# One layer of a retention language model on eight cores: constants made on the chip, a smaller rotation table, and the head variance as two fp32r products

## The chip, the cores and the metric

The kernel runs on all 8 cores of one Trainium2 chip. Each core works on one row of the batch of its own; the cores exchange nothing, but they load their data at the same time. The metric is the device time in microseconds (us) of the slowest of the eight cores, as a median of several executions. Engines are called by their short names: PE (matrix products), PEld (its weight loads), DVE, ACT, POOL, and SP, whose queue issues most transfers.

## The reference

The input is x, 8 rows of 1024 token numbers. For each row, with D = 256, 8 heads of 32, all in fp32:

```
h   = concat(token_table[x], category_table[x])             # 1024 x 256
xn  = layernorm(h)
Q,K = xpos(xn @ W_Q), xpos(xn @ W_K, downscale)             # rotation of pairs, per position
V   = xn @ W_V ;  G = silu(xn @ W_G)
S   = (Q @ K^T) * gamma_h^(n-m) for n >= m, else 0          # per head
Y   = S @ V
Yn  = (Y - mean(Y)) / sqrt(var(Y) + eps) * gn_w + gn_b      # over the 32 numbers of a head
h   = h + (G * Yn) @ W_O
h   = h + int8_product(layernorm(h), rhs)                   # rows and columns quantised by their absmax
```

The change touches the rotation tables of `xpos`, the mask n >= m, the identity used for transposes, and `var(Y)`.

## The kernel before

A core's 1024 positions are 8 tiles of 128 rows (`TILES`), numbered t = 0 to 7. For each tile the steps run: `gather` (POOL issues an indirect transfer), `stats1`/`aggregate1` (DVE), `log_var1`/`rstd1` (ACT, by groups of tiles 0, 1-2, 3-4, 5-7), `shift1` (DVE), `normalise1` (ACT; tile 0 on DVE), `transpose_x` (PE, with the identity), `split_high` (ACT, rounds to fp32r) and `split_low` (DVE, the rest). An fp32 product is made of three fp32r products, high*high, high*low and low*high: `project_qk` is the first two and `project_qk_rest` the third, `project_v` and `gate_product` have all three. The weights are split in the same way: `high_weights` k on ACT and `split_weights` k on DVE for the thirds Q, K and V (k = 0, 1, 2), `high_weights 3` and POOL's `split_gate` for W_G. V's weights are first centred over a head by `centre_v` on DVE, so that Y has mean 0 over a head and its variance is the mean of its squares.

`rotate` t (DVE) multiplies Q and K by a cosine table and, with the halves of each pair swapped, by a sine table; `add_rotated` t (POOL) adds the two. `transpose_qk` t (PE) and `copy_qk` t (ACT) turn the result. `update` t (PE) makes K^T V, `add_state` t (DVE) sums it. `scores` t (PE) are copied and masked: the first two heads of each group by `copy_scores` (ACT) and `mask_scores` (POOL), the others by `copy_masked` (DVE, times a causal matrix). `recall` t and `retain` t (PE) make Y from the state and from the scores. Then `square_y` t (ACT), `variance` t (PE: an fp32 product of the 128x128 matrix `head_mean`, which averages over each head, with the 128x256 squares), `log_variance` and `y_rstd` (ACT), `scale_y` and `gate_y` (DVE), `output` t (PE), `residual`, `row_maximum`, `row_scale`, `row_inverse` (DVE), `quantise` (ACT), `transpose_q` (PE), `copy_q` (ACT), `ffn` (PE), `dequantise` (DVE), `add_mean` and `add_result` (POOL, DVE for tiles 6 and 7) and `store` (SP). Tile 7 does its variance in two halves (`variance_by_group`).

Every engine does its steps in a fixed order written out by hand in `ORDER`, and waits on semaphores: an engine whose next step isn't ready does nothing else meanwhile. The buffers of most steps are rings of 3 tiles. `warm_up` steps are products of zeros that fill PE's time; 14 stand ahead of the order and 12 in it.

SP issues the loads in this order: ids; Q and K weights (256 KB each); identity (64 KB); when the Q weights are in, the rotation table of tile 0 (384 KB for one tile: 128 partitions x 768 numbers); when the K weights are in, the V weights; then table 1, the gate weights, causal matrix, head matrix and gn; table 2-3 after gather 5; the output and rhs weights after gather 7; table 4-7 after `rotated` reaches 2.

```python
            for k in range(2):
                sp.dma_start(w_sb[:, :, W_CUTS[k]], w_qkv[:, :, W_CUTS[k]]).then_inc(loaded_w[k], 16)
...
            def variance(t):
                after(loaded_late, 16 * LATE_LOADS)
                bank_s_read(2)
                pe.wait_ge(y2_done, t + 1)
                pe.matmul(ps_var, head_mean[:, :], y2[:, t % RING, :], start=True, stop=True).then_inc(var_done, 1)
```

Of the kernel before, what the change touches and what calls it, by code (L numbers as in the profile page):

```python
# [8 lines left out]
P = 128  # L9
# [20 lines left out]
GATHERS_FIRST = 8  # L30
RING = 3
QK_RING = 4
WARM_UP = 14
# [12 lines left out]
ACC_WITH_V = (1, 3, 5, 7,)  # L46
UNSHIFTED = sum(all(t in NORMALISE_ON_DVE for t in range(*g)) for g in GROUPS1)
# [5 lines left out]
        warm_up 0  warm_up 1  warm_up 2  warm_up 3  warm_up 4  transpose_x 0  warm_up 5  warm_up 6  warm_up 7  # L53
        project_qk 0  project_qk_rest 0  warm_up 100  warm_up 101  transpose_x 1  warm_up 102  warm_up 103
        project_qk 1  transpose_x 2  project_qk_rest 1  transpose_qk 0  project_qk 2  project_qk_rest 2  project_v 0
        transpose_x 3  gate_product 0  update 0  project_v 1  project_qk 3  transpose_x 4  gate_product 1
        transpose_qk 1  project_qk_rest 3  transpose_x 5  gate_product 2  project_v 2  transpose_x 6  gate_product 3
        project_qk 4  gate_product 4  transpose_qk 2  transpose_x 7  project_qk_rest 4  gate_product 5  project_v 3
        gate_product 6  project_qk 5  gate_product 7  project_qk_rest 5  transpose_qk 3  update 1  scores 0
        transpose_qk 4  project_qk 6  scores 1  retain 0  update 2  project_qk_rest 6  project_v 4  variance 0  # L60
        recall 1  update 3  retain 1  scores 2  project_qk 7  variance 1  transpose_qk 5  recall 2  update 4
        retain 2  scores 3  project_qk_rest 7  transpose_qk 6  project_v 5  variance 2  recall 3  update 5  retain 3
        scores 4  output 0  project_v 6  variance 3  recall 4  retain 4  project_v 7  variance 4  output 1  scores 5
        transpose_qk 7  recall 5  scores 6  update 6  retain 5  output 2  variance 5  recall 6  retain 6  scores 7
        output 3  transpose_q 0  variance 6  output 4  recall 7  retain 7  return_rhs 0  variance_by_group 14
        transpose_q 1  variance_by_group 15  ffn 0  output 5  transpose_q 2  ffn 1  transpose_q 3  output 6
        transpose_q 4  ffn 2  output 7  transpose_q 5  ffn 3  ffn 4  transpose_q 6  ffn 5  ffn 6  transpose_q 7
        ffn 7""",
    "vector": """
        stats1 0  aggregate1 0  split_weights 0  normalise1 0  split_weights 1  stats1 1  stats1 2  aggregate1 1  # L70
        aggregate1 2  split_low 0  shift1 1  stats1 3  rotate 0  split_low 1  centre_v 0  aggregate1 3  stats1 4
        split_low 2  aggregate1 4  split_weights 2  shift1 2  stats1 5  stats1 6  stats1 7  aggregate1 5
        aggregate1 6  aggregate1 7  rotate 1  shift1 3  split_low 3  split_low 4  rotate 2  split_low 5  centre_o 0
        add_state 0  split_low 6  rotate 3  split_low 7  rotate 4  quantise_rhs 0  rotate 5  copy_masked 0
        add_state 1  copy_masked 1  add_state 2  rotate 6  add_state 3  copy_masked 2  scale_y 0  copy_masked 3
# [50 lines left out]
def build(nc, ids, table, rot_t, w_qkv, w_g, w_o, gn, rhs, ident_d, mean_d, causal_d, out):  # L126
    with ExitStack() as ctx:
# [104 lines left out]

        loaded_ids = sem("loaded_ids")
        loaded_w = [sem(f"loaded_w{k}") for k in range(3)]
        loaded_ident = sem("loaded_ident")
# [860 lines left out]
```

## Time and profile before

| | |
|---|---|
| three runs, slowest core | 85.02, 85.55, 87.89 us, median 85.55 |
| the profiled execution | 84.94 us, of which 82.9 us are the span of its slowest core (core 1) |
| spans of the eight cores | 80.8 to 82.9 us |
| busy on core 1 | PE 70.8 us (85%), DVE 54.7, ACT 49.2, POOL 35.1 |
| moved by the transfers | 7.14 MB, of which 5.97 MB read from HBM by the hardware queue |

The profile is that of one execution, on its slowest core unless a core is named. A span runs from the first to the last instruction of a core. Busy times of different engines overlap; what counts is which engine's work ends last in each stretch.

### The profile page before, as it was taken

The numbers are of one execution on the slowest core, as the hardware profiler recorded it, in microseconds if no ns is written. First come the engines' busy times: TensorE is split into PE (matmuls) and PEld (weight loads), VectorE is DVE, ScalarE is ACT, GpSimd is POOL, SyncE is SP. The second block draws the span as 40 slices with busy tenths as digits, with TensorE's granted clock in tenths as the row PEclk, the third lists the DMA queues.
The fourth block names the chain that finished last, engine by engine and source line by source line (L and its number), as shares of the span: only waits on it lengthen the run. The fifth ranks groups of instructions, "written<-read, shape, count | busy, mean of one in ns | idle before, by whom it ended". The sixth has DMA issues, their size and how long they took to land.

```text
span 82.9 us, 2167 instructions; the slowest of 8 cores (80.8 to 82.9 us)
## 1 busy us (share of the span) xinstructions
PE 70.8 (85%) x812; PEld 56.7 (68%) x812; DVE 54.7 (66%) x155; ACT 49.2 (59%) x133; POOL 35.1 (42%) x42
## 2 busy tenths in 40 slices
PE   4998181999699999999999999999999998896510
PEld 4997151886489999987877686867776767665200
DVE  1000915999956878976466062977897689889990
ACT  6023212636899656458846467575679598998700
POOL 0187785055160706604734030314349562526730
PEclk9999999999999999999999999999999999999995
DMA  0698897987707950000000000000000000011333
GB/s 2 86 229 138 166 283 209 339 130 291 242 7 196 362 209 4 0 8 0 0 4 8 0 0 0 8 0 0 8 0 8 0 0 0 0 63 67 126 136 118
DMA packets 4217, 7.14 MB, mean 86 GB/s; under 512 B 752, under 2 KB 3184, under 8 KB 4080
## 3 DMA queue, kind: packets, MB, share of 16 engines
q1 hardware_dynamic: 3824, 5.97, 25.0%
q0 software_dynamic: 384, 1.05, 5.3%
q8 instruction: 6, 0.10, 0.4%
q14 instruction: 3, 0.02, 0.1%
HBM read 5.97 MB, written 1.05 MB: 85 GB/s over the span
## 4 chain that ended last, share of the span: by engine, by line
PE 60%; DMA 11%; DVE 11%; ACT 6%; issue 5%; POOL 3%; DVEq 0%
PE bank_o L810 9%; DMA h<-in_table,ids_sb 8%; PE bank_s L713 7%; PE bank_s L758 6%; PE bank_y L782 5%; PE bank_y L770 5%; PE bank_qk L698 5%; PE bank_s L724 5%; PE bank_qkt L736 4%; PE bank_s L800 4%; DMA ids_sb<-in_ids 3%; PE bank_qk L703 3%; POOL h L372 3%; PE bank_s L728 2%; PE bank_o L746 2%
## 5 line engine op out<-in xcount | busy, mean ns | idle before, releaser
L385 POOL TENSOR_TENSOR qk_rot<-rot_cos,rot_sin 128x512 f32<-128x512 f32 x8 | 10.3, 1282 | 14.6 <-DVE rot_sin L507 14.6
L390 POOL TENSOR_SCALAR_AFFINE_SELECT sT<-sT 128x512 f32<-128x512 f32 x8 | 5.1, 634 | 16.0 <-ACT sT L923 16.0
L372 POOL DMA_INDIRECT h<-in_table,ids_sb x8 | 8.2, 1020 | 5.1 <-DMA ids_sb<-in_ids 3.3
L844 PE MATMUL bank_qkt<-zeros 128*128 128x128 f32 x52 | 8.9, 340 | 1.1 <-DVE zeros L622 1.1
L475 DVE BATCH_NORM_STATS2 stats_sb<-h 128x6 f32<-128x256 f32 x8 | 3.2, 415 | 9.4 <-DMA h<-in_table,ids_sb 9.4
L844 PEld LDWEIGHTS bank_qkt<-zeros 128*128 128x128 f32 x52 | 8.6, 252 | 1.2 <-DVE zeros L622 1.1
L514 DVE TENSOR_TENSOR sT<-bank_s,causal 128x512 f32<-128x512 f32 x8 | 5.5, 689 | 5.3 <-PE bank_s L758 5.1
L810 PE MATMUL bank_o<-wo_sb,zT 128*128 128x257 f32 x32 | 8.8, 396 | 0.1
L810 PEld LDWEIGHTS bank_o<-wo_sb,zT 128*128 128x128 f32 x32 | 5.5, 190 | 1.7 <-DVE h2c L577 0.7
L416 POOL TENSOR_TENSOR res<-deq,h 128x256 f32<-128x256 f32 x6 | 4.3, 732 | 5.3 <-DVE deq L614 5.3
L923 ACT COPY sT<-bank_s 128x512 f32<-128x512 f32 x8 | 4.7, 586 | 2.4 <-PE bank_s L758 2.4
L703 PE MATMUL bank_qk<-w_hi,xT_lo 128*128 128x512 f32 x12 | 4.2, 432 | 2.1 <-issue 2.1
L401 POOL TENSOR_SCALAR h<-h2c 128x256 f32<-128x256 f32 x6 | 5.5, 920 | 1.1 <-DVE h2c L577 1.1
L758 PE MATMUL bank_s<-qkT 32*128 32x128 f32 x128 | 5.8, 296 | 0.0
L683 PE MATMUL bank_s<-ident,xhat 128*128 128x128 f32 x16 | 3.2, 283 | 2.8 <-DVE xhat L491 2.0
L758 PEld LDWEIGHTS bank_s<-qkT 32*128 32x128 f32 x128 | 4.3, 185 | 1.7 <-issue 1.7
L928 ACT ACTIVATE gates<-bank_s 128x256 f32<-128x256 f32 x8 | 3.1, 383 | 3.7 <-PE bank_s L728 3.7
L496 DVE TENSOR_TENSOR xT_lo<-bank_s,xT_hi 128x256 fp32r<-128x256 f32 x8 | 3.3, 417 | 2.9 <-ACT xT_hi L909 2.9
L782 PE MATMUL bank_y<-sT,v_sb 128*32 128x128 f32 x128 | 5.1, 276 | 0.0
L913 ACT COPY v_sb<-bank_s 128x256 f32<-128x256 f32 x8 | 3.0, 369 | 3.5 <-PE bank_s L713 3.5
L918 ACT COPY qkT<-bank_qkt 128x512 f32<-128x512 f32 x8 | 4.7, 588 | 0.5 <-PE bank_qkt L736 0.5
L736 PE MATMUL bank_qkt<-ident,qk_rot 128*128 128x128 f32 x32 | 4.9, 276 | 0.0
(107 smaller groups left out, 186.4 us busy)
## 6 DMA issues: line engine op xcount, KB each, us to landing
rot_sb<-in_rot_t SPq DMA_DIRECT2D x1, 1536.0 KB, 9.0
out<-res SPq DMA_DIRECT2D x8, 128.0 KB, 1.8
w_sb<-in_w_qkv SPq DMA_DIRECT2D x3, 256.0 KB, 4.3
rot_sb<-in_rot_t SPq DMA_DIRECT2D x2, 384.0 KB
rot_sb<-in_rot_t SPq DMA_DIRECT2D x1, 768.0 KB, 6.3
wg_sb<-in_w_g SPq DMA_DIRECT2D x1, 256.0 KB, 4.4
wo_sb<-in_w_o SPq DMA_DIRECT2D x1, 256.0 KB, 4.9
rhs_sb<-in_rhs SPq DMA_DIRECT2D x1, 256.0 KB, 4.9
```

Of the source, the lines that this page charges most:

```text
L372: pool.indirect_dma_start(h0[:, t, 0:D], None, table, bass.IndirectOffsetOnAxis(ap=ids_sb[:, t:t + 1], axis=0))\
L385: nc.gpsimd.tensor_tensor(qk_rot[:, t % QK_RING, :], rot_cos[:, t % RING, :], rot_sin[:, t % RING, :], ALU.add).then_inc(rot_added, 1)
L390: nc.gpsimd.affine_select(out=sT[:, t % RING, 0:2, :, :], in_=sT[:, t % RING, 0:2, :, :], compare_op=ALU.is_ge, fill=0.0, base=0, pattern= ...
L401: nc.gpsimd.tensor_scalar(h2[:, t, :], h2c[:, t, 0:D], h2c[:, t, D:], None, ALU.add)\
L514: nc.vector.tensor_tensor(sT[:, t % RING, 2:4, :, :], ps_s[:, 2:4, :].rearrange("p h (g n) -> p h g n", n=P), causal[:, :].unsqueeze(1).un ...
L703: ins = pe.matmul(qk_bank(t), xT_lo[:, t, k, :], w_hi[:, k, QK_CUT], start=False, stop=(k == KC - 1))
L713: ins = pe.matmul(ps_v, x[:, t, k, :], w[:, k, V_CUT], start=(n + k == 0), stop=(n == 2 and k == KC - 1))
L736: ins = pe.transpose(bank_qkt[:, m, :], qk_rot[:, t % QK_RING, m * P:m * P + P], ident[:, :])
L758: ins = pe.matmul(ps_s[:, h, g * P:g * P + P], qkT[rows, t % QK_RING, HG + g, :], qkT[rows, t % QK_RING, g, :], start=True, stop=True)
L782: ins = pe.matmul(ps_y(t)[rows, g * P:g * P + P], v_sb[:, t, g * P + h * HD:g * P + h * HD + HD], sT[:, t % RING, h, g, :], start=t + g == ...
L810: ins = pe.matmul(ps_out, zT[:, t % RING, k, :], wo_sb[:, k, :], start=(k == 0), stop=(k == KC - 1))
L844: pe.matmul(bank_qkt[:, 0, :], zeros[:, :], zeros[:, :], start=True, stop=True)
```

## The change

It does these things:

- The identity and the causal matrix are no longer loaded: POOL makes each with a memset and an affine select, ahead of its first gather. `head_mean` is made by DVE with five memsets and one copy to fp32r, after the zeros and eps columns. `transpose_x 0` waits for `constants` in place of `loaded_ident`.
- The sine table is stored once for the two halves of a pair, without sign; the rotation table is 2 x 256 in place of 3 x 256 numbers per position (3.0 MB becomes 2.0 MB). `add_rotated` becomes two POOL instructions, a subtraction for the first halves and an addition for the second, each on 128x256.
- `variance` of tiles 0 to 6 waits for two new POOL steps, `high_y2` (copy of the squares to fp32r) and `low_y2` (squares minus the high part), and does two fp32r products in place of one fp32 product. Tile 7 keeps the fp32 product.
- SP's order: Q weights; when they are in, K weights, table 0 and V weights at once; after table 0, table 1, gate weights and gn. The waits for the K and V weights on SP go.
- `project_qk` waits for the low part of the weights only ahead of its second pair of products.
- The orders of PE, DVE, ACT and POOL are written anew, and 31 warm-ups take the place of 26: 23 stand ahead of `transpose_x 0` in place of 19. `GATHERS_FIRST` becomes 99; it equals the number of no gather in either kernel.

```diff
-WARM_UP = 14
+WARM_UP = 16
+SPLIT_SQUARES = (0, 1, 2, 3, 4, 5, 6,)
...
+        warm_up 0  warm_up 1  warm_up 2  warm_up 3  warm_up 4  warm_up 5  warm_up 6  transpose_x 0  warm_up 7
+        warm_up 8  warm_up 9  warm_up 100  project_qk 0  project_qk_rest 0  warm_up 101  warm_up 102  transpose_x 1
+        warm_up 103  warm_up 104  project_qk 1  transpose_x 2  project_qk_rest 1  project_qk 2  project_v 0
+        project_qk_rest 2  gate_product 0  project_v 1  transpose_x 3  update 0  transpose_qk 0  project_qk 3
...
+        gate_product 6  project_v 3  gate_product 7  project_qk 6  scores 0  transpose_qk 4  project_qk_rest 6
+        project_v 4  update 2  retain 0  scores 1  update 3  recall 1  scores 2  retain 1  transpose_qk 5
+        variance 0  project_qk 7  project_qk_rest 7  scores 3  recall 2  retain 2  update 4  variance 1  project_v 5
+        transpose_qk 6  output 0  variance 2  recall 3  retain 3  update 5  scores 4  transpose_qk 7  recall 4
+        project_v 6  variance 3  retain 4  update 6  scores 5  output 1  project_v 7  variance 4  recall 5  retain 5
+        scores 6  output 2  recall 6  retain 6  transpose_q 0  variance 5  output 3  scores 7  output 4
+        transpose_q 1  variance 6  recall 7  retain 7  return_rhs 0  variance_by_group 14  transpose_q 2
...
+        split_weights 0  stats1 0  aggregate1 0  normalise1 0  stats1 1  aggregate1 1  split_weights 1  stats1 2
+        aggregate1 2  split_low 0  shift1 1  centre_v 0  split_low 1  rotate 0  split_weights 2  stats1 3  stats1 4
+        aggregate1 3  split_low 2  aggregate1 4  stats1 5  stats1 6  aggregate1 5  shift1 2  stats1 7  aggregate1 6
...
+        gather 0  gather 1  gather 2  gather 3  gather 4  gather 5  gather 6  gather 7  split_gate 0  add_rotated 0
+        double_means 0  add_rotated 1  add_rotated 2  add_rotated 3  add_rotated 4  add_rotated 5  mask_scores 0
+        high_y2 0  mask_scores 1  low_y2 0  add_rotated 6  high_y2 1  mask_scores 2  low_y2 1  mask_scores 3
+        high_y2 2  low_y2 2  add_rotated 7  high_y2 3  low_y2 3  mask_scores 4  add_mean 0  high_y2 4  low_y2 4
+        mask_scores 5  add_mean 1  high_y2 5  mask_scores 6  low_y2 5  high_y2 6  low_y2 6  mask_scores 7
+        add_mean 2  add_mean 3  add_mean 4  add_mean 5  add_result 0  add_result 1  add_result 2  add_result 3
...
+            load_w(0)
             sp.wait_ge(loaded_w[0], 16)
+            load_w(1)
             load_rot(0)
-            sp.wait_ge(loaded_w[1], 16)
-            sp.dma_start(w_sb[:, :, W_CUTS[2]], w_qkv[:, :, W_CUTS[2]]).then_inc(loaded_w[2], 16)
+            load_w(2)
             sp.wait_ge(loaded_rot[0], 16)
             load_rot(1)
-            sp.wait_ge(loaded_w[2], 16)
             sp.dma_start(wg_sb[:, :, :], w_g).then_inc(loaded_g, 16)
-            for dst, src in ((causal[:, :], causal_d), (head_mean[:, :], mean_d), (gn_sb[:, :], gn)):
-                sp.dma_start(dst, src).then_inc(loaded_late, 16)
+            sp.dma_start(gn_sb[:, :], gn).then_inc(loaded_late, 16)
...
-                nc.gpsimd.tensor_tensor(qk_rot[:, t % QK_RING, :], rot_cos[:, t % RING, :], rot_sin[:, t % RING, :],
-                                        ALU.add).then_inc(rot_added, 1)
+                for s, op in enumerate((ALU.subtract, ALU.add)):
+                    ins = nc.gpsimd.tensor_tensor(split_pairs(qk_rot[:, t % QK_RING, :])[:, :, s, :],
+                                                  split_pairs(rot_cos[:, t % RING, :])[:, :, s, :],
+                                                  split_pairs(rot_sin[:, t % RING, :])[:, :, s, :], op)
+                ins.then_inc(rot_added, 1)
...
+            def high_y2(t):
+                after(y2_done, t + 1)
+                after(var_done, t - RING + 1)
+                nc.gpsimd.tensor_copy(y2_hi[:, t % RING, :], y2[:, t % RING, :]).then_inc(y2_high, 1)
+
+            def low_y2(t):
+                after(y2_high, among(SPLIT_SQUARES, t))
+                nc.gpsimd.tensor_tensor(y2_lo[:, t % RING, :], y2[:, t % RING, :], y2_hi[:, t % RING, :].bitcast(F32),
+                                        ALU.subtract).then_inc(y2_low, 1)
...
+            def constant(n, made, fill, compare):
+                nc.gpsimd.memset(made[:, :], 1.0 - fill).then_inc(constants, 1)
+                pool.wait_ge(constants, n + 1)
+                nc.gpsimd.affine_select(out=made[:, :], in_=made[:, :], compare_op=compare, fill=fill, base=0,
+                                        pattern=[[1, P]], channel_multiplier=-1).then_inc(constants, 1)
+
+            constant(0, ident, 1.0, ALU.not_equal)
+            constant(2, causal, 0.0, ALU.is_ge)
...
             def project_qk(t):
-                after(low_w, 2)
+                after(high_w, 2)
...
             def variance(t):
-                after(loaded_late, 16 * LATE_LOADS)
+                after(mean_made, 2 + HPG)
                 bank_s_read(2)
+                if t in SPLIT_SQUARES:
+                    pe.wait_ge(y2_low, among(SPLIT_SQUARES, t))
+                    pe.matmul(ps_var, head_mean_r[:, :], y2_hi[:, t % RING, :], start=True, stop=False)
+                    pe.matmul(ps_var, head_mean_r[:, :], y2_lo[:, t % RING, :], start=False, stop=True).then_inc(var_done, 1)
+                    return
```

## Rows read from the trace of the kernel before

**Rows 1.** Cores: span and mean granted clock, cores 0 and 1.

```profile
core 0: 80.8 us, clock 0.983
core 1: 82.9 us, clock 0.989
```

**Rows 2.** Timelines, cores 0 and 1: start, duration (us) of transpose_x 3.

```profile
19.74 0.44 PE L683 MATMUL bank_s<-ident,xhat 128*128 128x128 f32 x2 [0.73 <-ACT xhat L904]
...
21.78 0.44 PE L683 MATMUL bank_s<-ident,xhat 128*128 128x128 f32 x2 [0.82 <-ACT xhat L904]
```

**Rows 3.** Busy by stretch, core 1: length, PE, PEld, DVE, ACT, POOL, clock, transfers.

```profile
3.00:13.00 10.00, 7.13 (x43) 6.38 (x42) 2.64 (x6) 2.10 (x5) 7.35 (x8) 1.00 0.91 194
...
42.00:66.00 24.00, 24.00 (x421) 17.83 (x419) 15.48 (x45) 15.63 (x41) 9.07 (x11) 1.00 0.01 3
```

**Rows 4.** The chain that ended last, core 1, up to 22 us.

```profile
6.42 6.85 DMA h<-in_table,ids_sb
...
20.06 1.04 DVE shift_sb L485
```

**Rows 5.** The same chain, 53 to 65 us, a tile's products.

```profile
53.59 0.71 PE bank_s L713 x6
54.30 0.43 PE bank_s L800 x2
...
60.56 0.26 PE bank_o L746 x16
...
61.26 1.06 PE bank_o L810 x4
...
63.90 0.66 PE bank_s L758 x16
```

**Rows 6.** Groups of instructions by shape: busy us, mean ns, then idle before.

```profile
L385 POOL TENSOR_TENSOR qk_rot<-rot_cos,rot_sin 128x512 f32<-128x512 f32 x8 | 10.3, 1282 | 14.6 <-DVE rot_sin L507 14.6
...
L401 POOL TENSOR_SCALAR h<-h2c 128x256 f32<-128x256 f32 x6 | 5.5, 920 | 1.1 <-DVE h2c L577 1.1
L390 POOL TENSOR_SCALAR_AFFINE_SELECT sT<-sT 128x512 f32<-128x512 f32 x8 | 5.1, 634 | 16.0 <-ACT sT L923 16.0
...
L416 POOL TENSOR_TENSOR res<-deq,h 128x256 f32<-128x256 f32 x6 | 4.3, 732 | 5.3 <-DVE deq L614 5.3
...
L934 ACT ACTIVATE y<-bank_y 128x256 f32<-128x256 f32 x7 | 2.7, 381 | 1.7 <-PE bank_y L782 1.5
```

**Rows 7.** Timeline of core 1, 19 to 24 us, POOL and DVE.

```profile
19.67 1.40 POOL L378 TENSOR_TENSOR wg_lo<-wg_sb,wg_hi 128x512 fp32r<-128x512 f32 x1 [1.88 <-ACT wg_hi L878]
...
20.06 1.03 DVE L485 SCALAR_TENSOR_TENSOR shift_sb<-mv,rstd_sb 128x2 f32<-128x2 f32 x1
...
23.40 0.15 DVE L485 SCALAR_TENSOR_TENSOR shift_sb<-mv,rstd_sb 128x3 f32<-128x3 f32 x1
```

**Rows 8.** Issues of transfers: KB each, median us from issue to landing.

```profile
out<-res SPq DMA_DIRECT2D x8, 128.0 KB, 1.8
w_sb<-in_w_qkv SPq DMA_DIRECT2D x3, 256.0 KB, 4.3
...
ident<-in_ident SPq DMA_DIRECT2D x1, 64.0 KB
```

**Rows 9.** DVE's timeline, rotate 0 on core 2, stats1 1 and 2 on core 3.

```profile
14.58 0.69 DVE L506 TENSOR_TENSOR rot_cos<-bank_qk,rot_sb 128x512 f32<-128x512 f32 x1 [1.17 <-PE bank_qk L703]
...
9.96 0.84 DVE L475 BATCH_NORM_STATS2 stats_sb<-h 128x6 f32<-128x256 f32 x2
```

**Rows 10.** Timeline of core 1, 1 to 15 us, warm-ups, first gather, project_qk_rest 0.

```profile
1.11 6.87 PE L844 MATMUL bank_qkt<-zeros 128*128 128x128 f32 x38 [1.11 <-DVE zeros L622]
...
3.77 1.17 POOL L372 DMA_INDIRECT h<-in_table,ids_sb  x1 [3.26 <-DMA ids_sb<-in_ids]
...
14.29 0.73 PE L703 MATMUL bank_qk<-w_hi,xT_lo 128*128 128x512 f32 x2 [2.13 <-issue]
```

**Rows 11.** The chain again, core 1, 70 us: copy_q on ACT.

```profile
70.45 0.27 ACT qT L1014
```

More of the change, by code:

```diff
@@ L52 @@
     "tensor": """
[L53 to L67, printed above, removed]
@@ new lines @@
+        warm_up 8  warm_up 9  warm_up 100  project_qk 0  project_qk_rest 0  warm_up 101  warm_up 102  transpose_x 1
+        warm_up 103  warm_up 104  project_qk 1  transpose_x 2  project_qk_rest 1  project_qk 2  project_v 0
+        project_qk_rest 2  gate_product 0  project_v 1  transpose_x 3  update 0  transpose_qk 0  project_qk 3
+        transpose_x 4  project_qk_rest 3  gate_product 1  transpose_qk 1  project_qk 4  transpose_x 5
+        gate_product 2  project_qk_rest 4  transpose_x 6  update 1  gate_product 3  project_v 2  transpose_x 7
@@ new lines @@
+        transpose_qk 2  gate_product 4  project_qk 5  gate_product 5  project_qk_rest 5  transpose_qk 3
+        gate_product 6  project_v 3  gate_product 7  project_qk 6  scores 0  transpose_qk 4  project_qk_rest 6
+        project_v 4  update 2  retain 0  scores 1  update 3  recall 1  scores 2  retain 1  transpose_qk 5
+        variance 0  project_qk 7  project_qk_rest 7  scores 3  recall 2  retain 2  update 4  variance 1  project_v 5
+        transpose_qk 6  output 0  variance 2  recall 3  retain 3  update 5  scores 4  transpose_qk 7  recall 4
@@ L123, in group_of, with build @@
     return next(k for k, (first, end) in enumerate(groups) if first <= t < end)
-def build(nc, ids, table, rot_t, w_qkv, w_g, w_o, gn, rhs, ident_d, mean_d, causal_d, out):
+def build(nc, ids, table, rot_t, w_qkv, w_g, w_o, gn, rhs, out):
     with ExitStack() as ctx:
@@ L625, in _ @@
             marks["eps"] = n[0]
+            nc.vector.memset(head_mean[:, :], 0.0).then_inc(mean_made, 1)
+            dve.wait_ge(mean_made, 1)
+            for h in range(HPG):
+                rows = slice(h * HD, h * HD + HD)
+                nc.vector.memset(head_mean[rows, rows], 1.0 / HD).then_inc(mean_made, 1)
+            dve.wait_ge(mean_made, 1 + HPG)
+            nc.vector.tensor_copy(head_mean_r[:, :], head_mean[:, :]).then_inc(mean_made, 1)
             steps = {"centre_v": centre_v, "split_weights": split_weights, "centre_o": centre_o,
@@ L696, in project_qk @@
                 for n, w in enumerate((w_hi, w_lo)):
+                    if n:
+                        after(low_w, 2)
                     for k in range(KC):
```

119 lines of the change are left out of this document (57 added, 62 removed).

## The prediction

> **What bounds the kernel now.** I read the cores first, then the chain that ended last, then busy time by stretch, then the timelines of the places that the change touches.
>
> Core 1 ends last at 82.9 us, core 0 first at 80.8 [rows 1]. I looked for the point from which all cores run alike and found it at `transpose_x 3`: it starts at 19.74 on core 0 and 21.78 on core 1 [rows 2], so what follows is 80.8 - 19.74 = 61.1 us and 82.9 - 21.78 = 61.1 us. The other six cores give 61.1 to 61.4. The kernel is therefore a front of 19.7 to 21.8 us that differs from core to core, and a body of 61.1 us that doesn't. On core 1 the chain of the front goes through a gather that keeps DVE waiting until 13.3 us, and then almost wholly through DVE to `shift1 2` [rows 4]; from 3 to 13 us the transfers move 194 GB/s with 0.91 of the DMA engines' time busy, while DVE is busy 2.64 us of 10 [rows 3]. The body up to 69 us is PE's: from 42 to 66 us PE is busy 24.00 of 24.00 us, DVE 15.48, ACT 15.63 and POOL 9.07 [rows 3]. A microsecond of PE work taken out there is a microsecond gained as long as its inputs are in time; one taken from the others is worth nothing. The last 14 us are a chain through ACT, PE and DVE.
>
> **The variance.** One `variance` takes 0.43 us of the chain (a fp32 product, two records), and the six fp32r products of `project_v`, of the same 128x256 shape, take 0.71 us, 0.118 each [rows 5]. Two of them are 0.24 us, so each of tiles 0 to 6 gives 0.43 - 0.24 = 0.19 us, 1.35 us in all, if PE never waits for POOL.
>
> What POOL adds between `square_y` and `variance` is a copy and a subtraction. The subtraction of 128x256 has its row, 0.73 us [rows 6]. The copy has none on POOL: the masking pass with one input does 512 columns in 0.63 us, so half of it, some 0.35 us, is the lower end, and `add_mean`, 0.92 for 256 columns [rows 6], the upper. I take 0.45, since a copy is nearer to the masking pass in what it reads. The path is then: squares 0.38 [rows 6], copy 0.45, one masking step that may stand ahead 0.63, subtraction 0.73, and 0.1 us for each of three hand-overs (an estimate), 2.5 us; with the upper copy 3.0. Against it stands the PE work between the end of `retain` t and `variance` t in the new order, from the same rows: the shortest is tile 4, `update` 0.26 + `scores` 0.66 + `output` 1.06 + `project_v` 0.71 = 2.7 us [rows 5]; tiles 2 and 3 have 2.9 and 2.8, the others 3.1 to 4.3. So the cover is just there on the three shortest and good elsewhere. If the copy costs the upper end and ACT is one step late (0.5 us), three or four tiles lose some 0.4 us each, about 1.5 us, which would eat the gain. **Term: -1.2 us, bounds -1.35 and +0.15.**
>
> POOL's load in the 24 us grows from 9 us by about 7 x (0.45 + 0.73) = 8.3, to 17: not a bound by itself. `add_rotated` in two halves costs 2 x 0.73 against 1.28 [rows 6], +0.18 per tile; the new order gives `transpose_qk` t more PE work ahead of it than that, so I cost it at nothing; uncovered it would be 0.18 on each of 8 tiles, 1.4 us, and that belongs to the rival on POOL. DVE does the same rotation work on the same shapes.
>
> **The constants.** POOL waits 3.26 us for the ids ahead of its first gather on core 1 [rows 10] (2.2 on most others). Four instructions on 128 columns: between 0.1 each and the 0.63 of the 512-column pass, 0.4 to 2.5 us. I take 1.2 us, hidden; the upper end would push the gathers by 0.3 us on most cores. DVE's seven stand in its wait for the first gather. The 4 more warm-ups ahead of `transpose_x 0`: 19 warm-ups end at 1.11 + 6.87 = 7.98 us, the last of them at two records per 0.21 us, so 23 end at 8.8, still ahead of the 8.9 to 10.0 at which `transpose_x 0` starts now. Free.
>
> **The loads.** By the time gather 2 and the V weights land, 64 KB of identity and 128 KB of table 0 are gone: 192 KB at 194 GB/s [rows 3] is 1.0 us, if the transfers' rate is what holds them. Zero is the other end, since POOL issues a gather each 1.2 us and each has a latency of its own. Against it, the K weights now start only when the Q weights have landed. The three weight transfers took 4.3 us from issue to landing, a 128 KB store at a quiet time 1.8 [rows 8]. The Q weights alone should land at about 4.5 us (an estimate between these), the K weights 4.3 us later at 8.8, and `high_weights 1` ends at about 9.5, ahead of `split_high 0` which it now precedes. `project_qk 0` then starts about 10.5, where it starts now. Were it 1 us later still, it would not matter: PE stands idle for 2.13 us ahead of `project_qk_rest 0` at 14.29 [rows 10], which waits for `split_low 0`, queued on DVE behind gather 2. The Trainium skill (SBUF — State Buffer, "The DMA setup-cost knee") says that each transfer pays a roughly fixed 2 us that doesn't shrink with its bytes. That speaks against this part: two loads in series pay it twice, and the case in which this decides is the second rival. **Term: -0.5 us, bounds -1.0 and +0.3.**
>
> **The order of the front.** On DVE `centre_v` (1.7 us) moves ahead of `split_low 1` and `rotate 0`; `split_weights 1` moves behind `stats1 1`; `shift1 2` moves behind `stats1 5, 6` and `aggregate1 5`. I laid core 1's steps out by their present durations from the same gather-2 time, 13.29. `shift1 2` then ends at 21.2 to 21.7 instead of 21.1, and `transpose_x 3` starts 0.1 to 0.6 later; but PE has by then done `gate_product 0` and `project_v 1` (1.4 us) and not `transpose_qk 0` (0.4), 1.0 us more work than now, and has a hole of 0.5 us soon after. Sum on core 1: about 0. Other cores have holes that `centre_v` fills: DVE stands 1.17 us ahead of `rotate 0` on core 2 [rows 9]. On core 3 gathers 1 and 2 were there together, so their statistics ran back to back in 0.84 us [rows 9]; there the moved `split_weights 1` would cost 0.66 us. **Term: -0.3 us, bounds -1.0 and +0.7.**
>
> One stall of the front deserves a look. `shift1 2` took 1.03 us where the next of its kind took 0.15, and it ended at 21.09, just when POOL's `split_gate` (19.67 + 1.40 = 21.07) did [rows 7]: a DVE instruction stood still until POOL's was done. In the new order `split_gate` is early but `add_rotated 0` can stand in the same place, so I give this stall back in nothing. The Trainium skill (SBUF — State Buffer, "Who interferes with whom") states that DVE's instructions with two SBUF inputs and POOL's that read SBUF share a port pair by an exclusive lock; the trace agrees in this place (1.03 against 0.15 us). It speaks against 14 more POOL instructions in the body, and is the third rival.
>
> **The tail.** From 69 us the order is nearly the same; `copy_q 1` has gone from the ACT chain ahead of the last tile's `y_rstd` (0.27 us of the chain at 70.45 [rows 11]). Two more `add_mean` stand behind `mask_scores 7` on POOL, off the path. **Term: -0.2 us, bounds -0.4 and +0.4.**
>
> **Sum.** -1.2 - 0.5 - 0.3 - 0.2 = -2.2 us on a profiled execution of 84.94 us (82.9 of span and 2.0 around it). The median of the three runs is 0.6 us above it; I take the difference to the median: 85.55 - 2.2 = 83.35, **83.3 us**. The bounds add up to -3.75 and +1.55, if all fall together.
>
> **The rivals.** First, **POOL late for PE**: the copy near 0.9 us, or the masks behind copy and subtraction, so that PE's saving turns into waits; the variance term is 0 and the rest stands. For it: the 2.7 us of cover against 2.5 to 3.0. Against: POOL is idle for over half of the stretch. It gives 84.6. Second, **the front doesn't move**: the serial loads and gather latency give back what the bytes save; both front terms are 0, which gives 84.15; it decides if gather 2 still lands 11 to 13 us from the start. Third, **the shared lock**: DVE's `gate_y` (two SBUF inputs) is held for a POOL instruction of 0.45 or 0.73 us on most tiles; DVE has 8.5 us of slack in 24 us [rows 3], so little reaches PE; 0.15 us on each of 7 tiles gives 84.4. Fourth, on the other side, **POOL's queue becomes the bound**: `mask_scores` 1 to 7 stand behind copies and subtractions that wait for ACT's squares, `retain` waits for the masks, and the squares wait for `retain`: a loop of squares, copy, subtraction, mask, `retain`. With 0.92 for the copy, 0.73, 0.63, 0.38 and halved rotations it passes PE's 4 us per tile only if ACT is a step late in each; from there a tile costs 0.6 us, seven cost 4.2, and 83.3 + 4.2 = 87.5. Fifth, **a larger gain**: the gathers land a full microsecond earlier and `centre_v` fills holes on the slowest core as well: 82.0. That the change doesn't do what it says is excluded for the product (the shape and type decide) and possible for the bytes only in the sense of the second rival.
>
> **How the numbers follow.** Forecast 0.45; larger gain 0.13; POOL late 0.14; front unmoved 0.13; lock 0.09; queue bound 0.06. About 2% of 85.55, 1.7 us, is what a measurement of this kernel can tell from no change. The forecast's own spread, 82.6 to 84.0, lies for the most part below 83.84; with the larger gain that makes 0.55 faster. The rest of it, and rivals one to three, are within 2%: 0.40. Slower: 0.05. The range takes in the larger gain and the three middling rivals with half a microsecond of run-to-run spread: 81.8 to 85.3.
>
> **What would show it.** Right: each `variance` of tiles 0 to 6 at 0.24 us in the chain and no PE wait for POOL's low part; PE busy without a hole from 24 to 66 us; POOL's four constants over before the ids land; `transpose_x 3` to the end shorter by about 2 us (1.0 of it only because more PE work stands ahead of that point), and the gathers landing up to 1 us earlier. Wrong: PE or PEld idle ahead of `variance` with POOL as the releaser; POOL instructions much longer than 0.73 us; `retain` waiting for `mask_scores`; DVE's tiny instructions taking 0.6 to 1 us more often than now; `project_qk 0` starting after 11.5 us for want of the K weights.

## The result, and the profile after

The changed kernel takes 86.27 us (median of 4 runs, 86.10 to 90.13) where the kernel before takes 85.28 beside it (4 runs, 84.86 to 87.89). The ratio is 1.0141, 95% interval 1.0096 to 1.0186: slower by 1.4%. The forecast was 83.3, faster by 2.6%, with a range of 81.8 to 85.3. The profiled execution took 86.1 us. In some executions one die runs some per cent slower at a lower clock, whatever the kernel: the ratios leave out these and others far from the fastest, and the counts of late cores below leave out a die at a mean clock under 0.9.

The cores of the changed kernel, with the mean granted clock, to set against [rows 1]:

```profile
core 0: 82.2 us, clock 0.980
core 1: 79.8 us, clock 0.977
core 2: 81.0 us, clock 0.958
...
core 5: 84.4 us, clock 0.938
```

Core 1 is 3 us shorter than core 1 before; core 5 is 1.5 us longer than the longest before. `transpose_x 3`, the point of [rows 2], on cores 1 and 5 (start, duration):

```profile
20.69 0.38 PE L721 MATMUL bank_s<-ident,xhat 128*128 128x128 f32 x2
...
25.43 0.38 PE L721 MATMUL bank_s<-ident,xhat 128*128 128x128 f32 x2
```

From there to the end core 1 takes 79.8 - 20.69 = 59.1 us and core 5 84.4 - 25.43 = 59.0; all eight give 58.9 to 59.2, where before had 61.1 to 61.4. The body is some 2.2 us shorter everywhere, of which 1.0 is PE work now done ahead of that point. So the loss is all in the front of the slowest core, and the front is what has to be explained.

**The body.** The chain that ended last, core 5, around 57 to 61 us, which answers to [rows 5] (L842 and L843 are the two products of `variance`):

```profile
56.75 0.90 PE bank_s L753 x6
57.65 0.12 PE bank_s L842
57.76 0.11 PE bank_s L843
...
61.01 0.12 PE bank_s L842
61.13 0.12 PE bank_s L843
```

`variance` takes 0.24 us in place of 0.43, and PE waits for no POOL step there. Groups of POOL (busy, mean ns, idle before), to [rows 6]; and busy by stretch on core 5, to [rows 3] (columns length, PE, PEld, DVE, ACT, POOL, granted clock, share and GB/s of transfers):

```profile
L395 POOL TENSOR_TENSOR qk_rot<-rot_cos,rot_sin 128x256 f32<-128x256 f32 x16 | 11.5, 737 | 8.1 <-DVE rot_sin L538 8.0
...
L414 POOL CAST y_hi<-y 128x256 fp32r<-128x256 f32 x7 | 2.8, 397 | 5.2 <-ACT y L980 5.1
...
L418 POOL TENSOR_TENSOR y_lo<-y,y_hi 128x256 fp32r<-128x256 f32 x7 | 5.1, 729 | 0.3
```

```profile
3.00:13.00 10.00, 7.02 (x49) 6.64 (x48) 3.42 (x9) 1.74 (x4) 7.67 (x8) 0.98 0.84 177
12.00:20.00 8.00, 4.82 (x17) 4.13 (x18) 2.07 (x6) 1.98 (x6) 0.55 (x1) 0.57 0.81 235
...
42.00:66.00 24.00, 23.93 (x457) 19.06 (x457) 16.29 (x46) 17.37 (x44) 16.19 (x26) 1.00 0.01 3
```

The copy costs 0.397 us (0.45 taken), the subtraction 0.729 (0.73), and POOL is busy 16.19 of the 24 us (17). PE is busy 23.93 of 24.

**The front of core 5.** From 12 to 20 us PE is busy 4.82 of 8 and the granted clock is 0.57. ACT's timeline from 8 us on, and then PE's from the start (start, duration, what, and in brackets the idle time before and its releaser; `remote` stands for a releaser that the profile can't place):

```profile
8.94 0.62 ACT L921 CAST w_hi<-w_sb 128x512 fp32r<-128x512 f32 x1
14.66 0.37 ACT L955 CAST xT_hi<-bank_s 128x256 fp32r<-128x256 f32 x1 [5.10 <-remote]
```

```profile
1.10 7.59 PE L890 MATMUL bank_qkt<-zeros 128*128 128x128 f32 x46 [1.10 <-DVE zeros L653]
9.37 0.44 PE L721 MATMUL bank_s<-ident,xhat 128*128 128x128 f32 x2 [0.68 <-issue]
9.65 1.06 PE L890 MATMUL bank_qkt<-zeros 128*128 128x128 f32 x8
15.18 1.19 PE L738 MATMUL bank_qk<-w_hi,xT_hi 128*128 128x512 f32 x2 [4.47 <-ACT xT_hi L955]
16.17 1.05 PE L738 MATMUL bank_qk<-w_lo,xT_hi 128*128 128x512 f32 x2
```

ACT is free for `split_high 0` (L955) at 9.56, and both transposes of tile 0 are recorded as ended by 9.81, but it starts at 14.66. It waits for nothing but PE's signal for them, and that signal is recorded at 14.64, 4.8 us after the recorded end. PE, which needs `split_high 0` for `project_qk 0`, stands still for 4.47 us, after which its clock is at the lower level (1.2 GHz): the first pair of `project_qk 0` takes 1.19 us where an undisturbed core has 0.70. On core 7 the same wait is 1.74 us, until 11.78. Below, this is called the late signal. The kernel before has it as well, on core 3 and for the second tile (its PE records end the transposes at 12.9):

```profile
14.75 0.37 ACT L909 CAST xT_hi<-bank_s 128x256 fp32r<-128x256 f32 x1 [2.35 <-remote]
```

The other cores have a smaller trouble: `high_weights 1` now waits for the K weights and starts at 8.9 to 11.6 us (before: 6.2 to 7.0), and ACT's `split_high 0` stands behind it.

Below, a **late core** is one whose span is over 82.0 us (over 84.5 in variants of the kernel before, 83.5 in the one with fp32 variances), some 2 us above the usual core of that kernel. It is read from the span alone: whether its signal was late is known for the one profiled execution of each kernel.

### The profile page after: what moved, and what is told of

It is laid out like the page before. It is cut to its first block, busy times and chain, and to the rows that moved or that the text cites. A ratio compares the mean times of both kernels' runs of the same rounds, so it can differ in the third digit from the quotient of the medians.

```text
span 84.4 us, 2218 instructions; the slowest of 8 cores (79.8 to 84.4 us)
## 1 busy us (share of the span) xinstructions
PE 71.7 (85%) x822; PEld 59.3 (70%) x822; DVE 54.7 (65%) x161; ACT 49.3 (58%) x133; POOL 44.8 (53%) x68
## 4 chain that ended last, share of the span: by engine, by line
PE 71%; ACT 7%; another core or an unknown queue 6%; issue 5%; DMA 5%; DVE 3%; SPq 0%; DVEq 0%; ACTq 0%
PE bank_o L856 8%; PE bank_qk L738 8%; PE bank_s L753 7%; PE bank_s L798 6%; PE bank_y L822 5%; PE bank_qkt L776 5%; DMA w_sb<-in_w_qkv 5%; PE bank_s L764 5%; PE bank_y L810 5%; PE bank_qk L743 4%; PE bank_y L738 2%; PE bank_s L768 2%; PE bank_s L721 2%; PE bank_s L866 2%
## 5 line engine op out<-in xcount | busy, mean ns | idle before, releaser
L395 POOL TENSOR_TENSOR qk_rot<-rot_cos,rot_sin 128x256 f32<-128x256 f32 x16 | 11.5, 737 | 8.1 <-DVE rot_sin L538 8.0
L890 PE MATMUL bank_qkt<-zeros 128*128 128x128 f32 x62 | 10.4, 337 | 1.1 <-DVE zeros L653 1.1
L890 PEld LDWEIGHTS bank_qkt<-zeros 128*128 128x128 f32 x62 | 10.2, 254 | 1.3 <-DVE zeros L653 1.1
L955 ACT CAST xT_hi<-bank_s 128x256 fp32r<-128x256 f32 x8 | 3.0, 376 | 9.4 <-remote 5.1
L738 PE MATMUL bank_qk<-w_hi,xT_hi 128*128 128x512 f32 x12 | 4.5, 456 | 4.6 <-ACT xT_hi L955 4.5
L572 DVE SCALAR_TENSOR_TENSOR yn<-bank_y,gn_sb,y_rstd 128x128 f32<-128x128 f32 x14 | 4.2, 344 | 4.0 <-ACT y_rstd L989 2.4
L387 POOL TENSOR_TENSOR wg_lo<-wg_sb,wg_hi 128x512 fp32r<-128x512 f32 x1 | 1.3, 1293 | 9.7 <-ACT wg_hi L924 9.7
L738 PEld LDWEIGHTS bank_qk<-w_hi,xT_hi 128*128 128x128 f32 x12 | 2.0, 209 | 5.1 <-issue 4.6
L414 POOL CAST y_hi<-y 128x256 fp32r<-128x256 f32 x7 | 2.8, 397 | 5.2 <-ACT y L980 5.1
L418 POOL TENSOR_TENSOR y_lo<-y,y_hi 128x256 fp32r<-128x256 f32 x7 | 5.1, 729 | 0.3
```

The lines of the kernel that those rows point to most:

```text
L395: ins = nc.gpsimd.tensor_tensor(split_pairs(qk_rot[:, t % QK_RING, :])[:, :, s, :], split_pairs(rot_cos[:, t % RING, :])[:, :, s, :], spli ...
L418: nc.gpsimd.tensor_tensor(y2_lo[:, t % RING, :], y2[:, t % RING, :], y2_hi[:, t % RING, :].bitcast(F32), ALU.subtract).then_inc(y2_low, 1)
L738: pe.matmul(qk_bank(t), xT_hi[:, t, k, :], w[:, k, QK_CUT], start=(n + k == 0), stop=False)
L890: pe.matmul(bank_qkt[:, 0, :], zeros[:, :], zeros[:, :], start=True, stop=True)
```

## The experiments

They ran in four groups, each beside the kernel before on one chip, and each group on a chip of its own: e1 to e3, e4 to e7, e8 to e11, and e12 with e13. The medians of before in these groups were 86.02, 86.21, 85.58 and 85.87. e1, e3, e5 and e7 have a late core in every execution and no ratio; for them medians are compared.

### Two parts undone, and the K weights' order on its own

**e1_k_with_q**: the change, with the K weights issued beside the Q weights.

```diff
             load_w(0)
-            sp.wait_ge(loaded_w[0], 16)
             load_w(1)
+            sp.wait_ge(loaded_w[0], 16)
             load_rot(0)
```

> The changed kernel with one edit: the loads of the Q and the K weights are issued back to back, as in the kernel before, and the wait for the Q weights stands behind both. In the changed kernel the rounding of the K weights started at 8.9 to 11.5 us over the eight cores, against 6.2 to 7.0 before, and on five of the eight later than 10.9. Theory 1 (the K weights in series with the Q weights hold up ACT's queue, and the split of tile 0 behind them): the K weights are rounded by about 7 us again, the split of tile 0 follows its transpose at about 10, transpose_x 3 moves from a median of 22.3 to 20.5 or earlier, and the time falls by 1.5 to 2.5 us to about 84, below the kernel before. Theory 2 (the front is late because an engine's queue stands still for reasons of its own, as ACT did for 5.1 us on core 5, whatever the weights do): the front moves by under 0.5 us and the slowest core keeps a long stall, 85.5 to 86.5. Theory 3 (POOL's new steps cost the loss): no change, as the body is untouched.

Measured 86.50 (86.29 to 86.83, 8 runs). `high_weights 1` starts at 8.2 to 9.1 and no longer waits for its weights. Cores 0 to 3 take 78.2 to 80.1 us; cores 4 to 7 take 82.5 to 84.5, each with the late signal: waits of 4.79, 4.27, 3.34 and 5.11 us. ACT on core 4:

```profile
8.80 0.60 ACT L921 CAST w_hi<-w_sb 128x512 fp32r<-128x512 f32 x1
14.19 0.37 ACT L955 CAST xT_hi<-bank_s 128x256 fp32r<-128x256 f32 x1 [4.79 <-remote]
```

So the serial load isn't what sets the slowest core (theory 2). It does cost the others something: the median of the cores up to 82.0 us is 79.1 in this kernel and 80.6 in the change, though on different chips.

**e2_before_series**: the kernel before with the order of weight and table loads of the change, all else as it was.

> The kernel before with one edit: its loads of the weights in the order of the changed kernel (Q weights, identity, and when the Q weights are in, K weights, table 0 and V weights at once; no wait for the K and V weights on SP). Bytes, steps and orders of the other engines stay. Theory 1 (the serial load of the K weights): the rounding of the K weights moves from 6.2 to 7.0 to some 10 us, and because it stands ahead of the statistics' log and of the split of tile 0 in ACT's queue, the front is 1.5 to 2.5 us later: 86.8 to 87.8. Theory 2 (stalls of their own): under 0.7 us slower. Theory 3 (POOL's steps): no change at all.

Measured 87.29 (86.58 to 93.67, 6 runs), ratio 1.0175 (1.0091 to 1.0259). With before's order of steps on ACT everything stands behind `high_weights 1`. Core 0:

```profile
5.57 0.62 ACT L873 CAST w_hi<-w_sb 128x512 fp32r<-128x512 f32 x1 [3.50 <-DMA w_sb<-in_w_qkv]
11.09 0.62 ACT L873 CAST w_hi<-w_sb 128x512 fp32r<-128x512 f32 x1 [4.90 <-DMA w_sb<-in_w_qkv]
```

`transpose_x 0` starts at 10.6 to 13.6 us. This order of loads (the K weights in series, the V weights issued earlier) costs 1.5 us or so with before's order of steps; the change's own order, with `log_var1 0` ahead of `high_weights 1`, hides some of it (e9 below).

**e3_fp32_variance**: the change with `SPLIT_SQUARES = ()` and no high_y2 and low_y2 on POOL.

> The changed kernel with the variance of tiles 0 to 6 as one fp32 product again and without the 14 POOL steps; constants, tables, loads and all orders stay. It prices the split alone. By the prediction's term (0.19 us on each of seven tiles, PE never waiting for POOL) it is 1.3 us slower than the changed kernel, with transpose_x 3 at the same time and the rest 1.3 us longer: 87.5. If POOL's steps made PE wait, it is the same or faster than the changed kernel (86.3 or less) in spite of the longer products.

Measured 87.71 (87.37 to 90.07, 8 runs). Each `variance` is back to one record group of 0.43 us in the chain, and `transpose_x 3` to the end takes 60.3 to 60.7 us against 58.9 to 59.2: the split saves 1.4 us and costs nothing. The late signals stay: waits of 2.08 to 5.17 us on four cores.

### How many warm-ups

The change has 23 warm-up products (46 records in the PE row above) ahead of `transpose_x 0`; before has 19 [rows 10].

**e4_fewer_warm_ups** is e1_k_with_q with before's counts:

```diff
-WARM_UP = 16
+WARM_UP = 14
...
-        ... warm_up 4  warm_up 5  warm_up 6  transpose_x 0  warm_up 7
-        warm_up 8  warm_up 9  warm_up 100  project_qk 0 ...
+        ... warm_up 4  transpose_x 0  warm_up 7
+        warm_up 8  warm_up 9  project_qk 0 ...
```

> The changed kernel with the K weights' load issued beside the Q weights' (as e1_k_with_q) and with the warm-up matmuls cut back to the counts of the kernel before: 14 and 5 ahead of transpose_x 0 in place of 16 and 7, three behind it in place of four. Theory A (the PE's completion signals come late when TensorE has been given too many instructions by about 9 us: 94 to 113 of them were recorded in the three kernels that stalled, 78 to 87 in the two that hardly did): split_high 0 no longer waits 3 to 5 us for transposes that are recorded as ended; transpose_x 3 at 19.5 to 21.5 us on all cores, the slowest span 80 to 81 us, the time 82.0 to 83.5. Theory B (the late signals come from something else that the change did: the constants made on chip, the missing load of the identity, the smaller sine table, the order of the steps): cores 4 to 7 stall as in e1_k_with_q, 3 to 5 us, and the time stays at 86 to 87.

Measured 83.99 (81.69 to 89.52, 6 runs), ratio 0.9767 (0.9640 to 0.9893). In the profiled execution `transpose_x 3` starts at 19.1 to 21.0 and the slowest span is 80.0, as theory A had it; two cores have 2.2 us of the wait left, at the second tile as in the kernel before. Two of the six executions still have late cores, and the median is 0.5 us above theory A's 82.0 to 83.5.

**e5_before_more_warm_ups** is the kernel before with 23 ahead and one more behind.

> The kernel before with the warm-up counts of the changed one (16 and 7 ahead of transpose_x 0, four behind it), nothing else changed. Theory A: stalls of ScalarE or VectorE behind TensorE signals of 2 to 5 us on some cores, and 86.5 to 89 us. Theory B: no more of them than in the kernel before, and 85.3 to 86.3.

Measured 88.35 (88.05 to 89.50, 7 runs), where the kernel before beside it has 86.21 (84.80 to 88.36): in the profiled execution cores 1 and 3 end at 85.9 and 86.1, the others at 81.2 to 83.9. ACT on core 1:

```profile
8.53 0.20 ACT L899 ACTIVATE rstd_sb<-ln_var 128x1 f32<-128x1 f32 x1
14.64 0.37 ACT L909 CAST xT_hi<-bank_s 128x256 fp32r<-128x256 f32 x1 [5.90 <-remote]
```

The transposes are recorded as ended at 9.68. Nothing but the warm-ups was touched, and a loss as large as the change's is there.

**e6_weights_first** is e4_fewer_warm_ups with `high_weights 1` ahead of `log_var1 0`.

> e4_fewer_warm_ups with high_weights 1 moved back ahead of log_var1 0 on ScalarE, as the kernel before has it. Theory A: as e4_fewer_warm_ups or up to 0.5 us faster, since ScalarE copies the K weights while it would wait for the first tile's statistics: 81.7 to 83.3. Theory B: the stalls stay and with them 86 to 87.

Measured 84.22 (83.57 to 85.31, 6 runs), ratio 0.9876 (0.9784 to 0.9968). The stalls are as rare as in e4_fewer_warm_ups, and the step's place gains nothing; the 81.7 to 83.3 was missed.

**e7_identity_loaded** is e1_k_with_q with the identity loaded.

> e1_k_with_q with the identity loaded by a transfer again, issued behind the K weights' (POOL makes only the causal mask). Theory A: the warm-up counts are those of the changed kernel, so the stalls stay on several cores: 86 to 87. Theory B with the identity as its cause (a wait of TensorE for the transfer that spaced its work): no stalls, 82.5 to 84.

Measured 86.36 (85.99 to 87.64, 7 runs): cores 1 and 3 wait 5.28 and 5.25 us. The identity isn't the cause.

**e9_change_fewer_warm_ups** is the change itself with the warm-up edit of e4_fewer_warm_ups and nothing else.

> The changed kernel with nothing but its warm-ups cut back to the counts of the kernel before (the K weights' load stays behind the Q weights'). If the warm-ups are the cause of the loss and the K weights a second, smaller one: no core stalls 3 to 5 us; high_weights 1 still waits until about 9 to 11 us, transpose_x 3 at 21 to 23, slowest span 81 to 82.5, the time 83.5 to 85, between e4_fewer_warm_ups (83.99) and the changed kernel (86.27). If the K weights' order matters as much, 85 to 86.

Measured 83.71 (82.55 to 84.37, 6 runs), ratio 0.9732 (0.9632 to 0.9832). So the warm-ups cost the change 86.27 - 83.71 = 2.6 us (against the kernel before on the same chip, a ratio of 0.9732 in place of 1.0141), and the K weights in series 0.6 us on the usual core: it takes 80.4 us, against 79.8 in e4_fewer_warm_ups (1.5 us by the change and e1_k_with_q; both pairs are across chips). Three of the six executions still have a late core.

### Their number, or how busy they keep PE

**e8_wide_warm_ups** is e1_k_with_q with half as many warm-ups of twice the columns.

```diff
-WARM_UP = 16
+WARM_UP = 8
...
-                pe.matmul(bank_qkt[:, 0, :], zeros[:, :], zeros[:, :], start=True, stop=True)
+                pe.matmul(bank_qkt[:, 0:2, :], zeros[:, 0:P], zeros[:, :], start=True, stop=True)
```

> e1_k_with_q with each pair of its 128-column warm-up matmuls made one of 256 columns (12 ahead of transpose_x 0 in place of 23, and 2, 1, 1 behind it): TensorE is as busy as in e1_k_with_q, with half the warm-up instructions. Theory A1 (the late signals come from the number of TensorE instructions in the first 9 us): no stalls of 3 to 5 us, slowest span 80 to 81, 82 to 84. Theory A2 (they come from how busy TensorE is or how short its pause ahead of transpose_x 0, whatever the number of instructions): cores stall as in e1_k_with_q, 86 to 87.

Measured 82.59 (81.37 to 88.96, 6 runs), ratio 0.9603 (0.9503 to 0.9704). PE on core 0:

```profile
1.24 8.27 PE L890 MATMUL bank_qkt<-zeros 128*128 128x256 f32 x24 [1.24 <-DVE zeros L653]
9.79 0.44 PE L721 MATMUL bank_s<-ident,xhat 128*128 128x128 f32 x2 [0.28 <-DVE xhat L522]
10.07 1.03 PE L890 MATMUL bank_qkt<-zeros 128*128 128x256 f32 x4
10.79 0.78 PE L738 MATMUL bank_qk<-w_hi,xT_hi 128*128 128x512 f32 x2
```

PE is busy for 8.27 us ahead of the transposes, as much as on any core of the change (6.9 to 8.3), with a pause of 0.28 us, and one core in 44 is late. This speaks against theory A2 (how busy PE is). No kernel with 46 records ran on this chip; of those that did, the kernel before and e9_change_fewer_warm_ups, with 38 records and PE busy for some 7.1 us, had 6 late cores in 88 and 4 in 48.

**e10_eight_first** is e4_fewer_warm_ups with `WARM_UP = 8`, **e11_before_eight_first** the kernel before with the same.

> e4_fewer_warm_ups with 8 warm-ups in place of 14 ahead of the wait for the identity (13 ahead of transpose_x 0 in all, from 19). Theory A1: the last stalls (2.2 us on two cores of e4_fewer_warm_ups) go too, every core's span at 78 to 80.5, the time 81.5 to 83. Rival: TensorE pauses from about 3.5 to 9 us, its granted clock is at half in project_qk 0 (1.2 us instead of 0.7 for its first pair), and the front loses 1 to 2 us: 83.5 to 85.

> The kernel before with 8 warm-ups in place of 14 ahead of the wait for the identity. Theory A1: the stalls that it has itself in some executions (cores at 84 to 86 us beside others at 82.5) go, every span at 81 to 83, the time 84.5 to 85.2 with less spread than the kernel before. Rival: half the clock at the start, 86 to 87.5.

Measured 82.66 (81.92 to 82.86, 6 runs), ratio 0.9692 (0.9622 to 0.9763), and 84.75 (84.50 to 85.97, 6 runs), ratio 0.9963 (0.9874 to 1.0052). Of 96 cores none is late. For the kernel before this takes away the worst executions (highest 85.97 in place of 89.69) and is worth 0.8 us of the median; the ratio, which leaves most of those executions out, shows no gain. The rival's clock is there too. e10_eight_first, PE on core 0, and its busy time from 9 to 11 us, with the granted clock at 0.50:

```profile
1.11 5.28 PE L890 MATMUL bank_qkt<-zeros 128*128 128x128 f32 x26 [1.11 <-DVE zeros L653]
9.41 0.69 PE L721 MATMUL bank_s<-ident,xhat 128*128 128x128 f32 x2 [3.02 <-DVE xhat L522]
9.89 1.49 PE L890 MATMUL bank_qkt<-zeros 128*128 128x128 f32 x6
11.03 1.20 PE L738 MATMUL bank_qk<-w_hi,xT_hi 128*128 128x512 f32 x2
```

```profile
9.00:11.00 2.00, 1.59 (x8) 1.60 (x9) 1.44 (x4) 0.79 (x2) 1.50 (x2) 0.50 1.03 282
```

After a pause of 3.02 us the first pair takes 1.20 us in place of 0.70; it costs less than one late signal.

**e12_eight_wide** is e8_wide_warm_ups with `WARM_UP = 4`; **e13_narrow** is e10_eight_first with each warm-up ahead of `transpose_x 0` made two of 64 columns.

> e8_wide_warm_ups with 4 of the 256-column warm-ups in place of 8 ahead of the wait for the identity: 8 wide ones ahead of transpose_x 0, as busy as 16 of the narrow ones, where e10_eight_first has 13 narrow and e4_fewer_warm_ups 19. Theory A1 (the number of TensorE instructions): no stalls, and a clock that falls less than in e10_eight_first; 81.5 to 82.7 us with every run inside 1 us. Rival: TensorE pauses as long as in e10_eight_first and the clock falls as there, so 82.4 to 83.2.

> e10_eight_first (13 warm-ups ahead of transpose_x 0, no core ever stalled) with each of these 13 made two of 64 columns: 26 instructions, more than the 23 of e1_k_with_q, with TensorE as little busy as in e10_eight_first. Theory A1 (the number of instructions): the stalls of 3 to 5 us are back on some cores in most executions, 85.5 to 88. Theory A2 (how busy TensorE is): none, and 82.4 to 83.2 as in e10_eight_first.

e12_eight_wide: 82.55 (81.94 to 88.22, 6 runs), ratio 0.9627 (0.9553 to 0.9701), no late core in 44, though not with every run inside 1 us (81.94 to 83.20 and one at 88.22 with a die at a clock of 0.84); the first pair takes 1.41 us on two cores of the profiled execution and 0.78 on the six others, so neither side of the expectation is settled. e13_narrow: 86.41 (86.18 to 86.89, 7 runs), ratio 1.0132 (1.0074 to 1.0191). Its usual core takes 82.0 us, so only those over 84.0 can be called late: 17 in 56. It didn't do what it was made for, which was to keep PE little busy. PE on core 0, ACT on core 7:

```profile
1.11 11.36 PE L890 MATMUL bank_qkt<-zeros 128*128 128x64 f32 x52 [1.11 <-DVE zeros L653]
12.26 0.64 PE L721 MATMUL bank_s<-ident,xhat 128*128 128x128 f32 x2
```

```profile
14.73 0.37 ACT L957 CAST xT_hi<-bank_s 128x256 fp32r<-128x256 f32 x1 [5.33 <-remote]
```

A record of 64 columns took 0.22 us (11.36 / 52), so PE was busy the whole time and the transposes themselves came 3 us late on every core. Most of the 5.33 us is this: cores 0 to 3, whose signals come at once, wait 3.4 to 3.8 us for the same reason, and on cores 4 to 7 the signal is 1.3 to 1.8 us behind the recorded end (12.89). With more records and a busier PE at once, neither its time nor its late signals are evidence on A1 against A2.

Together, with PE's busy time of the warm-ups ahead of `transpose_x 0` from the timeline of core 0, which differs by up to 1.4 us from that of other cores (e2_before_series is left out, as all its cores are later):

| kernel | records | us | late cores |
|---|---|---|---|
| e12_eight_wide | 16 | 6.2 | 0 of 44 |
| e8_wide_warm_ups | 24 | 8.3 | 1 of 44 |
| e10_eight_first and e11_before_eight_first | 26 | 5.3 to 5.5 | 0 of 96 |
| the kernel before, all four groups | 38 | 7.1 | 22 of 348 |
| e4_fewer_warm_ups, e6_weights_first, e9_change_fewer_warm_ups | 38 | 6.0 to 7.1 | 12 of 140 |
| e1, e3, e5 and e7 | 46 | 7.2 to 7.6 | 81 of 240 |
| the change | 46 | 8.3 | 11 of 28 |
| e13_narrow, over 84.0 | 52 | 11.4 | 17 of 56 |

The share of late cores rises with the number of records up to 46 (24 and 26 are alike), and doesn't follow the busy time. (In the change some cores are over 82.0 by the K weights alone: core 0, at 82.2, has no late signal.) A late core is in 17 of the 44 executions of the kernel before, and in every one of the 30 of e1, e3, e5 and e7. That the number and not the busy time decides rests on e8_wide_warm_ups, which ran on another chip than the kernels with 46 records.

**Few warm-ups don't remove the late signal.** No late core doesn't mean no late signal. With 16 to 26 records it is still there in the profiled executions, at the second tile in place of the first. e12_eight_wide, PE and ACT on core 5:

```profile
12.62 0.44 PE L721 MATMUL bank_s<-ident,xhat 128*128 128x128 f32 x2
14.74 0.37 ACT L955 CAST xT_hi<-bank_s 128x256 fp32r<-128x256 f32 x1 [2.18 <-remote]
```

`split_high 1` starts 1.7 us behind the recorded end of its transposes (13.06), within 0.1 us of the time at which `split_high 0` starts on core 5 of the change, and the core ends at 79.7 us all the same. The lag is 0.6 to 1.7 us on cores 4 to 7 there, 0.7 to 1.0 on three cores of e8_wide_warm_ups and 0.7 to 0.9 on two of e10_eight_first. So the runs show which tile the late signal meets, and that it lags by up to 5 us at the first and by under 2 at the second. They show no number of records below which it is gone: with 30 ahead of the transposes, all counted, it came in e12_eight_wide at 13 us, and with 38 it did not on seven cores of e4_fewer_warm_ups at 10.

## Why the prediction was wrong

**What bounds it.** Right: a front that differs from core to core and a body that doesn't, with PE as its bound.

**The constants.** Right as far as POOL goes: its four instructions end at 2.03 us on core 5, and the ids land at 2.79.

**The variance.** Right, mechanism and size: -1.2 forecast, -1.4 measured (e3_fp32_variance), 0.24 us for each pair, 0.397 for the copy (0.45 taken). No wait for POOL, no mask late; the rivals on POOL and its queue didn't occur, and 14 more POOL instructions brought no sign of the lock that would cost more than 0.3 us: the body as a whole is 61.2 - 59.0 - 1.0 = 1.2 us shorter, that much less than this term and the tail's together. Where the 0.3 went isn't traced; e3_fp32_variance has it too (60.3 to 60.7 where 61.2 - 1.0 = 60.2), so it isn't the split.

**The step that failed** is the last of "The constants": "The 4 more warm-ups ahead of `transpose_x 0`: ... Free." The sum behind it held on core 5, where they end at 8.7 (1.10 + 7.59), ahead of the transposes; over the cores it is 8.0 to 9.4, which delays the transposes by 0.2 us at most. But it costed them by PE's time alone. What they change is when the signal of the transposes behind them reaches ACT: with 46 records a third of the cores are late, the signal comes up to 5 us behind the recorded end, the slowest core sets the time, and the pause takes the clock down as well. e5_before_more_warm_ups shows it on the kernel before (86.21 to 88.35), e9_change_fewer_warm_ups gives it back (a ratio of 0.9732 in place of 1.0141). Why more products ahead make the signal late stays open. The wait stood in the profile of before, on core 3, and I read past it: the longest idle times with a releaser that can't be placed deserve a look on each core.

**The loads.** Not shown apart from the order of the front, with which they come to about the forecast (next paragraph), and off in their parts. The Q weights alone landed no earlier than both did (`high_weights 0` starts at 5.4 to 5.9 us, before 5.2 to 6.3), not at the 4.5 that I had put between two rows, and `high_weights 1` started at 8.9 to 11.6, not 8.8. The term took the rate for given, but it fell with the bytes: from 3 to 13 us 177 GB/s on core 5 against 194 on core 1 before, and on cores 0, 2, 4 and 6 154 to 183 against 205 to 224. The Trainium skill (SBUF — State Buffer, "The DMA setup-cost knee") states that a transfer pays a roughly fixed 2 us whatever its bytes; two in series pay it twice, which would put the K weights over 2 us behind the Q weights (an estimate from that figure). The trace agrees in direction: in e2_before_series, where ACT waits for nothing else between the two, the second `high_weights` starts 4.0 to 6.5 us after the first. In the change it costs the usual core 0.6 to 1.5 us, as ACT's new order has other steps there, and in e2_before_series, where the order hasn't, 1.5 us of the slowest core.

**The order of the front.** About right: without the extra warm-ups (e9_change_fewer_warm_ups) `transpose_x 3` starts at 19.6 to 22.8, median 20.8, before 20.5, with the 1.0 us more PE work ahead of it. That is -0.7 net; the two front terms were -0.8. It is a median over cores; the slowest starts at 22.8, before at 21.8.

**The tail.** From `rhs_rows` on ACT (70.91 on core 5, 69.32 on core 1 before) to the end it takes 13.5 us against 13.6: -0.1, forecast -0.2.

With that one step put right the rest comes out near the forecast: 1.2 for the body with the tail in it and 0.7 for the front are -1.9 us against -2.2, and e9_change_fewer_warm_ups measured 0.9732 of the kernel before, where the forecast was 83.3 / 85.55 = 0.974. That this is so close is in part luck: its interval is 0.9632 to 0.9832.

**The version to keep** is e12_eight_wide or e8_wide_warm_ups, 82.55 and 82.59 us, 3.7 and 4.0% below the kernel before; e10_eight_first, 82.66 and 3.1%, can't be told from them by its interval.

## What to carry to other kernels

That PE is idle doesn't make warm-up products free: count those that stand ahead of the first product that another engine waits for, and try fewer and wider ones. A time that is the slowest of eight cores is set by rare events, so an edit must be judged on every core, and a wait of some us on a signal whose sender is long done should be read before any term is summed. Moving a load behind another costs what stands behind it in its reader's queue (0.6 to 1.5 us here).

## What the hardware showed that was not expected

- PE's completion signals of transposes reached ACT up to 5.0 us after the transposes were recorded as ended. Where the lag was over 4 us, it ended between 14.1 and 14.8 us from the start of the core's span, whichever kernel or core it was; those at the second tile ended between 14.0 and 15.0. The hold isn't of one signal alone: on core 5 of e12_eight_wide that of `project_qk_rest 0`, recorded as ended at 12.26, comes at 14.66 too. PE's records hold modelled ends, so whether PE finished late or only its signal came late isn't known; nor why the number of products matters. The cores hit go with the chip: 4 to 7 in the profiled executions of e1 and e3, of e8 to e11 and of e12 and e13, and 0 to 3 in those of e4 to e7. Every execution timed here was recorded, so it stays open whether an unrecorded one stalls too.
- PE's records of the warm-ups follow each other at two rates. On core 0 of e1_k_with_q those of 128 columns are 0.21 us apart until 5.1 us and 0.11 from then on; on core 0 of e8_wide_warm_ups those of 256 columns are 0.43 and then 0.22. Those of 64 columns in e13_narrow are 0.21 apart to the end, at 12 us, and so are the 128-column ones behind them: at the slower rate 64 columns saved nothing over 128, and with them PE had not reached the faster one by then, for all that it had no pause. The first record of the granted clock is at 5.3 us in the first of these traces and at 14.8 in the last, so the earlier levels are read from the rates alone.
